# Windowed attention: keys, queries and values loaded once into rings of two-tile chunks

## The diff under test

Keys and values are stored without the zero blocks, and loaded once, two tiles at a time, into rings: keys of four such chunks, queries and values of three. A tile reads its key and value blocks where they lie in the ring; where the three blocks pass the ring's end, its scores are made by two matmuls. The first and the last tile of a sequence work on two blocks instead of three, in the scores, the maxima, the exponential and the products. One 128x384 mask is loaded at the start of the stage and stays in SBUF, as does the row of ones. The residual has three buffers instead of two. The order of the SyncE queue in a step is new, and before the first load all key and query buffers have been zeroed.

```diff
+TWO = 2 * P
+KEY_CHUNKS, QUERY_CHUNKS, VALUE_CHUNKS = 4, 3, 3
+RESIDUALS = 3
...
-                g_.memset(zero16[:], 0.0).then_inc(s_zero, 1)
                 g_.memset(zero32[:], 0.0).then_inc(s_zero, 1)
-                pool.wait_ge(s_zero, 6)
-                for b in range(B):
-                    for blk in (b * (NB + 2), b * (NB + 2) + NB + 1):
-                        for a in range(2):
-                            pool.dma_start(k_stack[a, :, blk * P:(blk + 1) * P].rearrange("(c p) t -> p c t", p=P),
-                                           zero16[:].rearrange("p (c t) -> p c t", c=2)).then_inc(s_pad, 16)
-                        pool.dma_start(v_rows[blk * P:(blk + 1) * P, :], zero32[:]).then_inc(s_pad, 16)
+                pool.wait_ge(s_zero, 5)
                 for h in range(HALVES):
                     pool.dma_start(out[TOKENS + h * P:TOKENS + (h + 1) * P, :], zero32[:, 0:D]).then_inc(s_pad, 16)
                     pool.dma_start(x_rows[TOKENS + h * P:TOKENS + (h + 1) * P, :], zero32[:, 0:D].bitcast(F16)).then_inc(s_pad, 16)
-                pool.wait_ge(s_pad, (12 + 2 * HALVES) * 16)
...
-        ks = sb("ks", [P, RING, PAIRS, 3 * P], F16)
-        qz = sb("qz", [P, RING, PAIRS, 2, P], F16)
-        vs = sb("vs", [P, 2, 3, H, VW], F32)
-        masks = sb("masks", [P, 2, 3 * P], BF16)
-        hh = sb("hh", [P, 2, D], F32)
+        ks = sb("ks", [P, PAIRS, KEY_CHUNKS * TWO], F16)
+        qz = sb("qz", [P, PAIRS, 2, QUERY_CHUNKS * TWO], F16)
+        vs = sb("vs", [P, 2 * VALUE_CHUNKS, H, VW], F32)
+        masks = sb("masks", [P, 3 * P], BF16)
+        hh = sb("hh", [P, RESIDUALS, D], F32)
...
-        s_stack = [sem(f"stacks_loaded{u}") for u in range(RING)]
-        s_mask = [sem(f"mask_loaded{r}") for r in range(2)]
-        s_vl = [sem(f"values_loaded{r}") for r in range(2)]
-        s_h1 = [sem(f"h1_loaded{r}") for r in range(2)]
+        s_keys = [sem(f"keys_loaded{c}") for c in range(KEY_CHUNKS)]
+        s_query = [sem(f"queries_loaded{c}") for c in range(QUERY_CHUNKS)]
+        s_mask, s_ones = sem("mask_loaded"), sem("ones_rows_loaded")
+        s_vl = [sem(f"values_loaded{c}") for c in range(VALUE_CHUNKS)]
+        s_h1 = [sem(f"h1_loaded{r}") for r in range(RESIDUALS)]
...
+        def key_blocks(t):
+
+            return [b for b in (t - 1, t, t + 1) if b // NB == t // NB]
+
+        def key_at(b):
+
+            return b % (2 * KEY_CHUNKS) * P
+
+        def query_at(t):
+
+            return t % (2 * QUERY_CHUNKS) * P
...
         def _(sp):
-            def load(i, u):
-
-                t = i * RING + u
-                wait(sp, s_pv, (t - RING) * QUADS + QUADS)
-                at = t * P + (t // NB) * 2 * P
-
+            def load_keys(c):
+
+                slot = c % KEY_CHUNKS
+                wait(sp, s_pt, (2 * (c - KEY_CHUNKS) + 3) * PAIRS)
                 for a in range(2):
                     for to, parts in ((0, 2), (2, 1)):
-                        sp.dma_start(ks[a * 64 + to * DH:a * 64 + (to + parts) * DH, u, :, :],
-                                     k.k_stack[a, 0:parts * P, bass.ds(at, 3 * P)].rearrange("(r p) t -> r p t", p=PAIRS))\
-                          .then_inc(s_stack[u], 16)
+                        sp.dma_start(ks[a * 64 + to * DH:a * 64 + (to + parts) * DH, :, slot * TWO:(slot + 1) * TWO],
+                                     k.k_stack[a, 0:parts * P, c * TWO:(c + 1) * TWO].rearrange("(r p) t -> r p t", p=PAIRS))\
+                          .then_inc(s_keys[slot], 16)
+
+            def load_queries(c):
+
+                slot = c % QUERY_CHUNKS
+                wait(sp, s_pt, (2 * (c - QUERY_CHUNKS) + 2) * PAIRS)
+                for a in range(2):
                     for to, parts in ((0, 1), (1, 2)):
-                        sp.dma_start(qz[a * 64 + to * DH:a * 64 + (to + parts) * DH, u, :, a, :],
-                                     k.q_stack[a, 0:parts * P, bass.ds(t * P, P)].rearrange("(r p) t -> r p t", p=PAIRS))\
-                          .then_inc(s_stack[u], 16)
-                sp.dma_start(ks[ONES_ROW:ONES_ROW + 1, u, :, :],
-                             k.valid_row[:, :, bass.ds(at, 3 * P)]).then_inc(s_stack[u], 16)
-
-            def load_mask(i, u):
-                t = i * RING + u
-                r = u % 2
-                wait(sp, s_max, (t - 1) * H)
...
-            def load_values(i, u):
-                t = i * RING + u
-                r = u % 2
-                at = t * P + (t // NB) * 2 * P
-                wait(sp, s_pv, (t - 1) * QUADS)
-                sp.dma_start(vs[:, r, :, :, :].rearrange("p j h w -> p j (h w)"),
-                             k.v_rows[bass.ds(at, 3 * P), :].rearrange("(j p) n -> p j n", p=P)).then_inc(s_vl[r], 16)
-
-            def load_residual(i, u):
-                t = i * RING + u
-                r = u % 2
-                wait(sp, s_h2o, (t - 1) * 16)
-                sp.dma_start(hh[:, r, :], k.h1_rows[bass.ds(t * P, P), :]).then_inc(s_h1[r], 16)
...
+            def load_values(c):
+                slot = c % VALUE_CHUNKS
+                wait(sp, s_pv, (2 * (c - VALUE_CHUNKS) + 3) * QUADS)
+                sp.dma_start(vs[:, 2 * slot:2 * slot + 2, :, :].rearrange("p j h w -> p j (h w)"),
+                             k.v_rows[c * TWO:(c + 1) * TWO, :].rearrange("(j p) n -> p j n", p=P)).then_inc(s_vl[slot], 16)
+
+            def load_residual(t):
+                r = t % RESIDUALS
+                wait(sp, s_h2o, (t - RESIDUALS + 1) * 16)
+                sp.dma_start(hh[:, r, :], k.h1_rows[t * P:(t + 1) * P, :]).then_inc(s_h1[r], 16)
...
             def body(t):
+                if known(t, -3):
+                    store_x(t - 3)
                 if known(t, 1):
-                    max_row(*tile(t, 1)[:2])
-                if known(t, 3):
-                    load(*tile(t, 3)[:2])
-                    load_mask(*tile(t, 3)[:2])
-                if known(t, 1):
-                    load_values(*tile(t, 1)[:2])
-                if known(t, -3):
-                    store_x(*tile(t, -3)[:2])
+                    max_row(t + 1)
+                if t % 2 == 1 and known(t, 5):
+                    load_keys((t + 5) // 2)
+                if t % 2 == 0 and known(t, 4):
+                    load_queries((t + 4) // 2)
+                if t % 2 == 1 and known(t, 3):
+                    load_values((t + 3) // 2)
+                if known(t):
+                    load_residual(t)
                 if known(t, -2):
-                    store(*tile(t, -2)[:2])
-                if known(t):
-                    load_residual(*tile(t)[:2])
-
-            for t in range(3):
-                sp.wait_ge(s_zero, t + 1)
-                sp.wait_ge(s_zq, t + 1)
-                load(0, t)
-                load_mask(0, t) if t < 2 else None
-            sp.wait_ge(s_zero, RING)
-            sp.wait_ge(s_zq, RING)
-            load_values(0, 0)
-            max_row(0, 0)
-            load_mask(0, 2)
+                    store(t - 2)
+
+            sp.dma_start(masks[:], k.mask_tab.bitcast(BF16)).then_inc(s_mask, 16)
+            sp.wait_ge(s_zero, PAIRS // 2)
+            sp.wait_ge(s_zq, PAIRS // 2)
+            load_keys(0)
+            load_queries(0)
+            load_keys(1)
+            sp.dma_start(ks[ONES_ROW:ONES_ROW + 1, :, :], k.valid_row).then_inc(s_ones, 16)
+            load_queries(1)
+            load_keys(2)
+            load_values(0)
+            max_row(0)
+            load_values(1)
...
+                blocks = key_blocks(t)
+                only = 2 if len(blocks) == 2 else 1
+                if blocks[0] == t - 1:
+                    g_.affine_select(out=pr[:, 0, :, :], in_=pr[:, 0, :, :], compare_op=ALU.is_ge, fill=0.0, base=0,
+                                     pattern=[[0, 2], [-1, P]], channel_multiplier=1).then_inc(s_sel, only)
+                if blocks[-1] == t + 1:
+                    last = pr[:, len(blocks) - 1, :, :]
+                    g_.affine_select(out=last, in_=last, compare_op=ALU.is_ge, fill=0.0, base=0,
+                                     pattern=[[0, 2], [1, P]], channel_multiplier=-1).then_inc(s_sel, only)
...
-            for u in range(RING):
-                g_.memset(ks[:, u, :, :].rearrange("p q t -> p (q t)").bitcast(F32), 0.0).then_inc(s_zero, 1)
+            for p in range(0, PAIRS, 2):
+                g_.memset(ks[:, p:p + 2, :].rearrange("p q t -> p (q t)").bitcast(F32), 0.0).then_inc(s_zero, 1)
...
-                a_.activation(probs[:, p % 4, :, :, :].rearrange("p j a t -> p (j a t)"),
-                              flat_pt(p), ACT.Exp, scale=SCALE).then_inc(s_exp, 1)
+                n = len(key_blocks(t))
+                a_.activation(probs[:, p % 4, 0:n, :, :].rearrange("p j a t -> p (j a t)"),
+                              flat_pt(p)[:, 0:n * TWO], ACT.Exp, scale=SCALE).then_inc(s_exp, 1)
...
-            for u in range(RING):
```

(133 more changed lines are left out.)

## What the kernel has to compute

```python
def reference(x, emb_table, Wqkv, bqkv, Wout, bout, Wg, bg, W1, b1, W2, b2):
    h = emb_table[x] + positions                      # x: (2, 2048) token numbers; D = 256
    h = h + attn(layernorm(h), Wqkv, bqkv, Wout, bout)
    h = h + ffn(layernorm(h), Wg, bg, W1, b1, W2, b2) # 8 experts, the best 2 of each token
    return h

def attn(x, Wqkv, bqkv, Wout, bout):
    H, W = 16, 128                                    # heads of width 16, blocks of 128 tokens
    qkv = (x @ Wqkv + bqkv).reshape(B, S, 3, H, Dh)
    ...
    kp = jnp.pad(kb, ((0, 0), (0, 0), (1, 1), (0, 0), (0, 0)))
    vp = jnp.pad(vb, ((0, 0), (0, 0), (1, 1), (0, 0), (0, 0)))
    kwin = jnp.concatenate([kp[:, :, :-2], kp[:, :, 1:-1], kp[:, :, 2:]], axis=3)
    vwin = jnp.concatenate([vp[:, :, :-2], vp[:, :, 1:-1], vp[:, :, 2:]], axis=3)
    scores = jnp.einsum('bhnqd,bhnkd->bhnqk', qb, kwin) * scale
    mask = (jnp.abs(kpos - qpos) <= W) & (kpos >= 0) & (kpos < S)
    scores = jnp.where(mask[None, None], scores, jnp.float32(-1e+30))
    out = jnp.einsum('bhnqk,bhnkd->bhnqd', jax.nn.softmax(scores, axis=-1), vwin)
    return out.transpose(...).reshape(B, S, dm) @ Wout + bout
```

## The kernel as it stood

| what | value |
|---|---|
| time, median of 3 runs | 1171.52 us (1162.11 to 1182.83) |
| the profiled execution's own time | 1169.27 us |
| span of its profile | 1167.4 us |
| mean granted TensorE clock | 0.921 of full speed |
| busy over the span: TensorE matmuls | 955.2 us (82%) |
| VectorE | 768.4 us (66%) |
| ScalarE | 549.7 us (47%) |
| GpSimd | 661.7 us (57%) |
| row maxima, first and last start | 192.1 us, 648.8 us |
| HBM read, written | 84.05 MB, 37.59 MB |

### Profiler output for the unedited kernel

One profiled execution on the slowest core, in us unless ns is written; L12 is line 12 of the kernel. 1 busy time (PEld: TensorE's weight loads), 2 busy tenths in 40 slices (PEclk: granted clock), 3 DMA queues, 4 the chain that ended last, 5 costly groups with the idle time before them and its releaser, 6 DMA issues. The chain is left out here.

```text
span 1167.4 us, 31956 instructions
## 1 busy us (share of the span) xinstructions
PE 955.2 (82%) x9912; PEld 689.6 (59%) x9913; DVE 768.4 (66%) x2573; ACT 549.7 (47%) x1031; POOL 661.7 (57%) x960
## 2 busy tenths in 40 slices
PE   0767783888878888888888842999999999999995
PEld 0233330355545555555555521888888888888884
DVE  6677675789889899889898641555555455455452
ACT  2454551366556566566565721444344334334331
POOL 6433341356667677667675752266566566566553
PEclk9977795799899899999998865999999999999998
DMA  7578795356556655666666212233232232232322
GB/s 229 175 254 288 247 304 148 80 120 123 107 113 124 116 121 119 119 109 126 120 122 107 61 33 73 22 49 50 49 47 47 49 48 47 49 49 45 49 46 28
DMA packets 151371, 122.94 MB, mean 105 GB/s; under 512 B 52489, under 2 KB 144905, under 8 KB 151116
## 3 DMA queue, kind: packets, MB, share of 16 engines
q1 hardware_dynamic: 132060, 95.23, 33.8%
q0 software_dynamic: 19200, 26.33, 12.5%
HBM read 84.05 MB, written 37.59 MB: 104 GB/s over the span
## 5 line engine op out<-in xcount | busy, mean ns | idle before, releaser
L900 DVE CUSTOM_DVE_ANT_0 junk<-psum,masks 128x384 bf16<-128x384 f32 x512 | 267.1, 554 | 53.1 <-DMA masks<-mask_tab 26.0
L864 ACT ACTIVATE probs<-psum 128x768 f32<-128x768 f32 x256 | 207.3, 811 | 172.1 <-PE psum L1071 168.7
L1323 ACT ACTIVATE gel<-psum,b_col 128x256 f32<-128x256 f32 x312 | 130.7, 470 | 256.1 <-PE psum L1460 255.9
L1299 POOL DMA_INDIRECT out<-y,dst_row x78 | 158.0, 2025 | 159.7 <-DVE y L1410 140.7
L1055 PE MATMUL psum<-ks,qz 112*128 112x384 f16 x512 | 179.9, 353 | 70.7 <-DMA ks<-valid_row 48.9
L1460 PE MATMUL psum<-xT_e,w 128*128 128x256 f16 x1872 | 213.6, 275 | 2.8 <-ACT xT_e L1314 2.8
L1475 PE MATMUL psum<-w,h 128*128 x1872 | 210.6, 273 | 0.0
L801 POOL TENSOR_SCALAR_AFFINE_SELECT probs<-probs 128x256 f32<-128x256 f32 x256 | 107.7, 421 | 175.3 <-ACT probs L864 173.8
L1460 PEld LDWEIGHTS psum<-xT_e,w 128*128 x1872 | 184.1, 98 | 26.1 <-issue 3.2
L1475 PEld LDWEIGHTS psum<-w,h 128*128 128x128 f16 x1872 | 181.2, 98 | 20.7
L1071 PE MATMUL psum<-qz,ks 113*128 113x256 f16 x768 | 133.7, 285 | 0.0
(11 more groups left out here) (150 smaller groups left out, 1202.7 us busy)
## 6 DMA issues: line engine op xcount, KB each, us to landing
w_in<-w SPq DMA_DIRECT2D x32, 512.0 KB, 5.7
vs<-v_rows SPq DMA_DIRECT2D x32, 408.0 KB, 4.6
ks<-k_stack SPq DMA_DIRECT2D x64, 192.0 KB
ks<-k_stack SPq DMA_DIRECT2D x64, 96.0 KB
v_rows<-v_t SPq DMA_DIRECT2D x8, 544.0 KB, 5.5
pe_xs<-pe_tab SPq DMA_DIRECT2D x32, 128.0 KB, 5.3
h_rows<-h_t SPq DMA_DIRECT2D x32, 128.0 KB, 4.1
q_stack<-qk SPq DMA_DIRECT2D x32, 128.0 KB, 2.3
```

The lines of the kernel that those rows point to most:

```text
L864: a_.activation(probs[:, p % 4, :, :, :].rearrange("p j a t -> p (j a t)"), flat_pt(p), ACT.Exp, scale=SCALE).then_inc(s_exp, 1)
L900: v_.tensor_tensor_reduce(out=junk[:, s % 2, :], in0=psum[:, s % 2, 0:3 * P], in1=masks[:, r, :], scale=1.0, scalar=-3.0e38, op0=ALU.add, ...
L1299: nc.gpsimd.indirect_dma_start(k.out, bass.IndirectOffsetOnAxis(dst_row[:, u, h:h + 1], 0), y[:, u, h, :], None, compute_op=ALU.add).then_ ...
L1323: nc.scalar.activation(gel[:, u % 2, f, :], psum[:, bank, at:at + SLOT], ACT.Gelu_apprx_tanh, bias=k.b1_col[:, bass.ds(e * FC + f, 1)], sc ...
```

## Forecast, written ahead of the run

The prediction took VectorE to bound the attention stage. Mask waits 26, score waits 8 and edge tiles 9, less 3 us for a later start, gave 40 us off 1171.5: about 1132 us, between 1110 and 1157.

## Measured

New time over old: 0.9629, so faster.

The changed kernel took 1126.46 us (median, 1124.93 to 1127.38) beside 1173.47 us for the kernel before: a ratio of 0.9629, 95% interval 0.9558 to 0.9700, some 44 us less by the ratio. The forecast was 1132 us, 1110 to 1157. The profiled execution has a span of 1125.6 us where the one before had 1167.4 us; the mean granted clock is 0.929 (0.921 before).

What follows compares the result with a forecast made beforehand.

Steps and rivals of the forecast that it cites:

- What bounds the stage: Attention stage: VectorE is the fullest engine, busy 52.56 of 60 us; its idle time and work can be won.
- The cause of the late loads: SyncE queue, attention stage: standing 68.1 us in 260 us at the residual buffer's store delays the next keys and mask.
- Mask in SBUF as a cause of its own: Attention stage: mask kept in SBUF, with earlier keys and a third residual buffer, removes VectorE's 26.0 us of mask waits.
- The size of the waits, 34 us: VectorE in the attention stage: all 26.0 us of mask waits and 8 of 16.3 us of score waits go.
- Edge tiles, 9 us: Four edge tiles lose a third of each row maximum: 11.9 us at most, 9 us taken.
- The later start, 3 us: Before the first score: all zeroing precedes loads and thirteen issues replace nine, costing about 3 us.
- The sum of 40 us: Whole kernel: 26 + 8 + 9 - 3 = 40 us off 1171.5 us.
- Slower by split score matmuls and a full TensorE: Attention stage: later start and split score matmuls cost more, TensorE sets the pace, near 1180 us; chance of slower 0.05.

## Review

### Why the prediction was right on the time and wrong on one cause

The main cause of the shorter time is lead, the time from a load's issue to its use. In the kernel before, the keys, queries and mask of a tile went out behind the row of maxima, nine issues and then the mask, in the step just before their use: in the step read the mask left 5.4 us ahead. With these loads put ahead of the maxima and released a little earlier (the same bytes and transfers, and a third residual buffer) the kernel took 1132.0 us instead of 1173.6 us, a ratio of 0.964; the whole change took 1126.5 us, 0.963. The changed kernel gets its lead another way: its loads still follow the row of maxima, but its rings let them go out two steps ahead, in the step at 417 us 19 us before their use. That the rings' lead does there what the order does in the other kernel is read from the traces, where all waits for keys and masks are gone in both; no run has the rings with late loads.

- **What bounds the stage: right.** The forecast said that VectorE is the fullest engine in the attention stage and that its idle time and its work are what can be won. VectorE went from 52 to 54 busy us in a 60 us stretch to 55 to 58, and the stage's row maxima from 456.7 to 413.0 us from first to last.
- **The cause of the late loads: wrong.** The forecast took late masks and late keys for one cause, which was right, and named the queue's stand at the store out of the residual buffer, which was wrong. Of the three means from which it took its gain, the mask kept in SBUF, keys ordered a step and more ahead and a third residual buffer, the second is the one that pays. With a third residual buffer alone the kernel took 1170.9 us, a ratio of 0.998 (0.994 to 1.002): the queue then stood 134.2 us at the row of maxima instead, and VectorE waited 29.3 us for masks (26.0 before). The stand at the store was the longest wait in the queue's list, but the next wait in the queue ended later; in the trace of before the residual load went out at 503.53 us and the maxima's row only at 505.32 us, when VectorE had made it (505.01 us, 0.28 us long). The Trainium skill says, in "DMA: Bandwidth & Descriptors", section "Anatomy of one DMA — SWDGE (gpsimd) path", that a DMA's semaphore wait is served on the issuing sequencer before dispatch; the trace shows the same on the SyncE queue, as the row went out 0.03 us after VectorE had ended, and the loads behind it began at 505.92 us.
- **Mask in SBUF as a cause of its own: small.** With the masks kept in SBUF alone the kernel took 1170.2 us, a ratio of 0.994 (0.991 to 0.998). VectorE's 26.0 us for masks became 23.6 us of idle time behind scores whose keys were late (TensorE waited 30.5 us for keys). The wait's name was that of the last transfer of a late queue.
- **The size of the waits, 34 us: right, by another split.** The forecast took all of VectorE's 26.0 us for masks and 8 of its 16.3 us for scores. From first to last maximum the earlier loads took off 35.8 us (456.7 to 420.9). Of VectorE's waits from 225 to 640 us the masks' 26.0 us and 6.5 of 10.6 us for scores went, and with them something that the forecast had no term for: 5.1 of 5.8 us of waits for the transposed maxima. Six of these eight waits (0.81 to 0.84 us each) fall where TensorE ran at half its clock, each time behind a wait of TensorE for keys of 1.4 to 3.1 us. In the trace of before, with the longest of these waits:

```profile
289.00:291.00 2.00, 1.61 (x31) 0.96 (x28) 1.96 (x8) 1.10 (x2) 1.18 (x3) 1.00 1.22 132
291.00:293.00 2.00, 0.00 (x0) 0.00 (x0) 0.49 (x3) 0.00 (x0) 0.44 (x2) 0.92 0.98 229
293.00:295.00 2.00, 1.34 (x5) 0.63 (x5) 0.56 (x2) 0.16 (x1) 0.00 (x0) 0.50 0.49 163
...
297.00:299.00 2.00, 2.00 (x27) 1.17 (x20) 1.13 (x8) 0.64 (x2) 1.83 (x4) 0.50 0.03 11
...
301.00:303.00 2.00, 1.98 (x39) 1.32 (x30) 2.00 (x12) 1.76 (x4) 1.82 (x5) 1.00 0.46 47
```

  (columns: stretch, then busy us of TensorE's matmuls, weight loads, VectorE, ScalarE, GpSimd, granted clock, DMA share, GB/s). TensorE does nothing from 291 to 293 us, then works at 0.50, the level of 1.2 GHz, and from 301 us on at 1.00 again. With the loads on time the clock is 1.00 in all stretches from 255 to 610 us. The Trainium skill, "TensorE: Matmul & The Clock Gate", section "HAM oscillation — how this bites in real kernels", describes this pattern of a DMA wait and a throttled stretch behind it; the trace agrees.
- **Edge tiles, 9 us: near.** These 9 us were for working the first and last tile of each sequence on two key blocks. That alone gave 8 us (1164.4 us, ratio 0.993, 4 to 12 us by the interval). With the loads on time it took 7.6 us from the stage's maxima (420.9 to 413.3). Where the gain lies while the loads are late is not shown: the two traces differ by 1.5 us in the maxima (455.2 and 456.7), less than that kernel's runs scatter.
- **The later start, 3 us: too small.** The forecast took it for thirteen issues before the first score instead of nine, with all zeroing ahead of them. It is 7.8 us (first maximum at 199.9 instead of 192.1 us). The first key load is issued at 188.9 instead of 183.5 us, since VectorE zeroes the query buffers in four pieces of 1.34 us (0.91 before) and the queue now waits for the last; the rest comes with the thirteen issues. A kernel with the loads first, the edges and no rings, which starts as before, has the same 413.3 us of maxima and a span 6.3 us shorter than the changed kernel.
- **The sum of 40 us: in part luck.** In the two traces the span went from 1167.4 to 1125.6 us, 41.8 us. Inside the stage the forecast had 43 us (26 for masks, 8 for scores, 9 for edge tiles) and the maxima lost 43.7. The start cost 4.8 us more than forecast, and the work behind the last maximum was 5.9 us shorter (512.7 instead of 518.6 us), for which the forecast had no term; the two nearly cancel. What shortened the end is not shown.
- **Slower by split score matmuls and a full TensorE: did not come.** This was the forecast's way to 1180 us. The matmuls' longest wait in the changed kernel is for VectorE's maxima (20.8 us in all from 225 to 610 us), so the second matmul at the ring's end has room.

Reading less (59.33 instead of 84.05 MB) shows no gain of its own: at a DMA share of 0.61, the kernel with the loads first keeps VectorE busy 58.19 of 60 us, and with the edge tiles added its maxima take as long as the changed kernel's (413.3 and 413.0 us, each in one trace). What stays open is how much the third residual buffer adds once the loads are early: 1138.0 us without it and 1132.0 us with it were measured on two chips, and the intervals of the ratios overlap. Open too is what the earlier release of the loads gives without their new place in the queue.

### What to carry to other kernels

A queue that issues loads in program order is a chain: ask for each load what it stands behind, when the last wait ahead of it ends, and how long before its use it goes out; a load that needs nothing but a free buffer goes ahead of everything that waits for results, or, with more buffers, goes out steps before its use. A long wait in a queue's list counts only if no later wait in the same queue ends after it, so before one wait is made the cause, take it away on paper and see where the queue stops next. Reading each block once is no gain where the transfers were late and not too many.

### What the runs showed of the hardware that was not expected

- A wait of some 3 us of TensorE cost more than itself: in the kernel before, behind a wait for keys of 3.05 us that ended at 293.66 us, the granted clock stayed at 0.50 in the stretches from 293 to 299 us, and VectorE waited another 0.84 us for a transposed row of maxima.
- Late loads also scatter the time. The kernel before took from 1163.72 to 1180.72 us in 23 runs on one chip; with the loads first it took from 1131.19 to 1133.82 us in four runs on the same chip. The four runs of the result show it too: 1162.11 to 1182.83 us for the kernel before, 1124.93 to 1127.38 us for the changed one.
- A key load took the SyncE queue as long to issue for two tiles at once (median 607 ns, 64 loads) as for one tile's three blocks (608 ns, 128 loads), so half as many key loads take half of the queue's time for keys.
